# Where TensorE contracts the diagonal's units in the first reading of an adjacency matrix

### Which function is being tuned?

```python
def gnn(x, adj, W):                        # first layer
    A_hat = adj + eye(8192)
    d = sum(A_hat, axis=1) ** -0.5
    return relu((d[:, None] * A_hat * d[None, :]) @ (x @ W.T))

x = x + gnn(layernorm(x), adj, W)
x = x + ffn(layernorm(x)[None])[0]         # second layer
# ffn: softmax over 64 slices per head (8 heads), slice tokens, a small state-space
# mixer over the 64 tokens, and the way back through the softmax weights
```

### What does the change do?

The diagonal units of row blocks 0 to 5 join `waiting` directly behind the degrees of their row block, and all that waits is contracted there. Those of row blocks 6 and 7 stay in `carried` as before.

```diff
         first.append(row)
         order.degrees(K, weights)
-        if held_before:
-
-            order.waiting += held_before
+        if K < blocks - 2:
+
+            order.waiting += held_before + diagonal
             while order.waiting:
                 order.contract()
-
-        carried = diagonal
+        else:
+
+            carried = held_before + diagonal
         held_before = held
```

### What did one profiled run look like?

How to read it: one execution, slowest core, us unless ns; L and a number is a source line. 1 busy time by engine, 2 the same in 40 slices (tenths; PEclk the granted TensorE clock), 3 DMA queues, 4 the chain that set the end, 5 groups by cost and what they waited for, 6 DMA issues and landing times. The chain is left out here.

```text
span 1699.2 us, 13568 instructions
## 1 busy us (share of the span) xinstructions
PE 1226.5 (72%) x3106; PEld 575.4 (34%) x3106; DVE 1126.1 (66%) x1364; ACT 701.8 (41%) x2961; POOL 916.3 (54%) x1210
## 2 busy tenths in 40 slices
PE   2124136257478488489679958999999999996698
PEld 1112012023133143134234424444444444442454
DVE  5455465556748749749839956877777777674644
ACT  3443443443444535535535520344444444345111
POOL 1011312424435546537728845799999999964101
PEclk9999668568678789789879978999999999998679
DMA  8997998888969959959959986798898988958555
GB/s 308 407 330 269 329 312 285 282 273 262 340 195 308 320 183 306 312 162 297 289 154 273 292 242 188 229 279 269 261 278 272 274 270 263 275 179 173 111 118 155
DMA packets 244016, 438.65 MB, mean 258 GB/s; under 512 B 88264, under 2 KB 138568, under 8 KB 243936
## 3 DMA queue, kind: packets, MB, share of 16 engines
q0 software_dynamic: 148992, 273.76, 55.2%
q1 hardware_dynamic: 94944, 164.03, 29.5%
HBM read 415.69 MB, written 20.97 MB: 257 GB/s over the span
## 5 line engine op out<-in xcount | busy, mean ns | idle before, releaser
L1478 POOL DMA_DIRECT2D raw<-in_adj x1024 | 728.9, 719 | 612.9 <-DVE turned L1044 279.8
L677 PE MATMUL acc<-turned,store 128*128 128x512 f32 x2048 | 947.3, 620 | 112.3 <-DVE turned L1044 107.5
L1044 DVE STREAM_TRANSPOSE turned<-raw 128x2048 f32<-128x2048 f32 x256 | 585.4, 2295 | 258.8 <-PE acc L677 258.8
L677 PEld LDWEIGHTS acc<-turned,store 128*128 128x128 f32 x2048 | 405.8, 200 | 633.0 <-issue 594.7
L906 ACT ACTIVATE x_in<-raw 128x256 f32<-128x256 f32 x576 | 232.2, 404 | 366.3 <-DMA raw<-in_adj 277.0
L1063 DVE TENSOR_REDUCE part_c<-raw 128x3 f32<-128x768 f32 x144 | 135.1, 938 | 84.2 <-DMA raw<-in_adj 83.0
L972 ACT ACTIVATE turned<-turned,neg_mx 128x64 f32<-128x64 f32 x512 | 170.3, 337 | 18.2 <-POOL turned L1521 18.1
L1059 DVE TENSOR_REDUCE part_n<-raw 128x1 f32<-128x1024 f32 x112 | 132.1, 1205 | 65.0 <-DMA raw<-in_adj 64.9
L715 PE MATMUL bank_d<-mid,row_st 128*128 128x4 f32 x32 | 7.9, 352 | 217.6 <-DVE nat L1117 217.6
L902 ACT ACTIVATE x_in<-raw 128x1024 f32<-128x1024 f32 x112 | 118.2, 1056 | 75.2 <-DMA raw<-in_adj 70.4
L906 ACT ACTIVATION_READ_ACCUMULATOR x_in<-raw 128x1 f32 x576 | 107.4, 186 | 0.0
(11 more groups left out here) (212 smaller groups left out, 813.4 us busy)
## 6 DMA issues: line engine op xcount, KB each, us to landing
raw<-in_adj POOLq DMA_DIRECT2D x1024, 256.0 KB, 6.0
raw<-in_adj SPq DMA_DIRECT2D x112, 1024.0 KB, 9.8
sw_dram<-turned SPq DMA_DIRECT2D x64, 256.0 KB, 4.5
raw<-sw_dram SPq DMA_DIRECT2D x64, 256.0 KB, 7.1
store<-in_x SPq DMA_DIRECT2D x32, 128.0 KB, 7.3
x_in<-in_x SPq DMA_DIRECT2D x16, 256.0 KB, 5.5
out_x<-turned POOLq DMA_DIRECT2D x16, 256.0 KB, 5.2
store<-in_L_ffn_hy_in_w SPq DMA_DIRECT2D x9, 256.0 KB, 13.2
```

The costliest lines, as they stand in the source:

```text
L677: ins = pe.matmul(acc[b][:, :], support(u.J)[:, w, :], columns(u)[:, w, :], start=(u.first and w == 0), stop=(u.last and w == NW - 1), ski ...
L1044: dve.transpose(columns(u)[:, :, p.r * PR:(p.r + 1) * PR].rearrange("p w (u q) -> p u w q", q=Q), raw[:, p.slot, :].rearrange("p (u w q) - ...
L1478: pool.dma_start(raw[Q * a:Q * (a + 1), p.slot, :], src).then_inc(g_in[p.slot], 16)
```

### What were the times without the change?

| | us |
|---|---|
| median of 3 runs | 1701.26 (1700.3 to 1702.12) |
| profiled execution | 1700.93, its span 1699.2 |
| PE busy | 1226.5 (72%) |
| DVE busy | 1126.1 (66%) |
| POOL busy | 916.3 (54%) |
| ACT busy | 701.8 (41%) |
| DVE's transposes L1044 idle until PE's L677 | 258.8 |
| POOL's loads L1478 idle until DVE's L1044 | 279.8 |

### What happened to the run time?

The edit saved 2.9% of the run time.

| | before | changed |
|---|---|---|
| median, us | 1701.69 (4 runs) | 1652.34 (4 runs) |
| ratio, 95% interval | 1 | 0.9705 [0.9688, 0.9722] |
| span of the profiled execution, us | 1699.2 | 1650.7 |

The account below looks back on a forecast made before the run. The prediction took the DMA engines to bound the first phase; from 1700.93 us, -44.5 for five holes, +4 for restarts and +4.5 for row 1 gave about -36, so 1665 us, range 1651 to 1684.

Parts of the forecast that it names:

- the hole behind L: Smaller DMA hole while the next row's first unit waits for the last below-diagonal unit's buffer; said to stay.
- DMA is the bound, and what stands still can be won: First phase: DMA engines are the limit, so the order on PE can win only the time they stand still.
- Rival C: First phase: lost DMA time is made up later in the row anyway, so no change, 1701; chance 0.05.
- the prediction's formula: DMA time lost in a window is its length x (1 - share / 1.04), 1.04 being a full share.
- G's transpose stops waiting: Rows 2 to 6: second unit's transpose waits for the first diagonal unit's buffer; in row 6, 15.03 us falls to 0.6.
- The holes of rows 3 to 6: One DMA stop in each of these rows goes: 6.5, 10.5, 10.2 and 11.9 us.
- Row 2, 5.4: Row 2: its DMA hole of 5.4 us goes, as ACT's copies of finished sums go on 14.4 us earlier.
- Four us given back for slow restarts: Rows 2 to 6: DMA isn't full just after a hole, so nearly 1 us a row is lost, bounds 0 and 10.
- Row 1 costs 4.5, bounds 0 and 15: Row 1: a new 12 us DMA hole from ACT's later copy of weight 11, less 7.5 us for the old hole.
- I could come to wait, 2.9 us of slack: Row 6: the next row's fourth unit reuses its first unit's buffer, now contracted later; 2.9 us to spare.
- Rival A: Rows 4 to 6: PE is the bound, each gives 7.5 us, and row 1 costs 15; 1682, chance 0.13.
- Rival B: Dense rows: lower PE clock ends the next row's first unit late, delaying its buffer; 1733, chance 0.07 including smaller such losses.

Follow-up runs that it names:

- Row block 5 alone: Against the kernel before, only row block 5's diagonal units come directly behind their degrees: 1689.6 us, ratio 0.9933.
- row block 1 alone: Against the kernel before, only row block 1's diagonal units come directly behind their degrees: 1690.58 us, ratio 0.994.
- the later copies: Kernel before with its old PE order; ACT's copies of finished sums stand ahead of piece 18 of the next row block instead of piece 10: 1690.13 us, ratio 0.9931.
- Row block 0 alone: Against the kernel before, only row block 0's diagonal units come directly behind their degrees: ratio 1.0007 [0.9992, 1.0022].

### Why was the prediction right, and where it was off?

The direction and the mechanism held; the size was 13 us short (36 forecast, 49 measured). The measured 1652.3 us lie 1.7 below the forecast's own range (1654 to 1676) and 1.3 above the low end of the whole one (1651 to 1684). That low end was argued from all holes, a neutral row 1 and some microseconds of the hole behind L; what took the place of the last was a second hole in row 2 that was not counted. That the range held is in part luck. By its steps:

- *DMA is the bound, and what stands still can be won.* Held. Row block 5 alone and row block 1 alone gave the length of their own holes and kept it to the end. Rival C (made up later) has nothing left: the rate behind a former hole is 295 GB/s at a share of 1.05, the same as behind a hole. The 435 GB/s that the Trainium skill (DMA: Bandwidth & Descriptors, "Where 436 GB/s comes from") gives as the fabric's ceiling were not reached in either case. Over the whole of rows 2 to 6 the DMA share goes from 0.88, 0.90, 0.91, 0.89 and 0.89 to 0.97, 0.96, 1.01, 0.96 and 0.99. By the prediction's formula that is 53 us less of standing still, beside 49 us of shorter rows; 3 to 9 us a row are still lost.
- *G's transpose stops waiting.* Held: 0.67 us left in row 6 where 0.6 was worked out. The kernel with d0 ahead of F and d1 behind it has the same 0.67, so it is d0's place that does it.
- *The holes of rows 3 to 6, 6.5 + 10.5 + 10.2 + 11.9 = 39.1.* Measured 7.7 + 10.6 + 8.4 + 11.7 = 38.4. Held in the sum, with row 5 1.8 us under its hole and row 3 1.2 over it.
- *Row 2, 5.4.* Mis-sized: 11.0. ACT's remaining wait, 4.5 us in the prediction, is 1.86. The prediction took one hole per row; row 2 has a second one at 300 to 308 that hangs on the same wait of ACT. Row block 1 alone and the later copies both remove the two together. The second one stands where ACT and DVE wait for one late turned piece while all slots are held. Why the first hole leaves the pieces in that order, some 20 us behind it, stays open.
- *Four us given back for slow restarts.* This term was not there: rows 3 to 6 together came out 0.7 us under their holes, not 4.
- *Row 1 costs 4.5, bounds 0 and 15.* Mis-sized, though its first steps held. The copy of weight 11 waits 18.03 us (forecast 17.2), DMA is empty from about 134 to 148 (forecast 136 to 148), the wait at weight 15 goes. But the row that I measured the cost against, 114.8 us, was the shortest of five profiles of the old order, which go up to 118.1. Row block 0 alone gives 1.0007 [0.9992, 1.0022], which is -1.4 to +3.7 us: less than the 4.5, and not to be told from the lower bound, 0.
- *I could come to wait, 2.9 us of slack.* No wait, but with less to spare: L ends near 701.45 (F's transpose starts at 701.48), so F's contraction ends near 701.45 + 3 x 6.86 = 722.0, and I's transpose starts at 722.46. The slack was about 0.4 us.
- *Row 7 and the second phase are only shifted.* -0.9 and -1.5 us.

Rival A (the dense rows give 7.5 us each) falls with row block 5 alone, 11.6. Rival B (the lower clock, F late) did not occur: the granted clock is 1.00 from L's end to F's end in rows 4 to 6 (701.5 to 722.0 in row 6), and I doesn't wait.

The difference adds up: row 2 5.6, restarts 4 - 0.7 = 3.3, row 1 1.7, row 7, the second phase and row 0 1.9; 12.5 us between 36 and 48.5.

### What carries over to other kernels?

When a queue's order decides which buffer comes free first, put the work that frees a buffer ahead of the work that must still wait for its own input: here no instruction was added or removed, and 49 us came from d0 and d1 no longer standing behind F. Look for the wait that empties the bound side, not for the busiest engine, and count every low window of the stretch, the later ones too: a stall can leave a second hole behind it. A unit pulled forward must be checked against everything that it is pulled past: two orders of one row block, 18 us of waiting in one place or 15 in another, came out alike within what these runs can tell, and a third had neither.

### What I had not expected

One and the same order of row 1 took 114.8 to 118.1 us in five profiles, so the length of a single row in one profile can't settle a question of 3 us. And the small order change of row 1 (d0 and d1 between weights 14 and 15) is worth 10.7 us against the mean of those five (105.8 and 116.6), more than the hole of 7.5 us that it aimed at. Most of it is DMA time all the same: over the whole row the share is 0.85 to 0.87 in the five profiles and 0.93 here, by the prediction's formula 20.4 us of standing still in the mean and 11.2 here. The kernel before, which gave the 7.5, is one of the two profiles of the five that stand still least (18.8 us).
